# One language-model block on one core: symbol comparison per token column in quarters, query rows by a product of their own, residual copies inside attention

**Trace summary.** One profiled execution on the slowest core, in us unless ns is written; L12 is line 12 of the kernel. 1 busy time (PEld: TensorE's weight loads), 2 busy tenths in 40 slices (PEclk: granted clock), 3 DMA queues, 4 the chain that ended last, 5 costly groups with the idle time before them and its releaser, 6 DMA issues.

```text
span 104.0 us, 1441 instructions
## 1 busy us (share of the span) xinstructions
PE 85.4 (82%) x435; PEld 67.6 (65%) x435; DVE 58.5 (56%) x174; ACT 55.4 (53%) x120; POOL 32.5 (31%) x65
## 2 busy tenths in 40 slices
PE   0081998499699995379999999999999999989940
PEld 0051437467499983369777777777777776779940
DVE  0998569688989555628809113404041329259870
ACT  0757814689998412213934564645556563118750
POOL 6963130039999624400000005415050505000000
PEclk9999999999999999955569999999999999999999
DMA  0589999090000000000000000000000000003774
GB/s 5 67 294 403 323 290 276 21 378 28 0 9 0 0 0 0 0 0 0 0 0 0 6 0 0 0 0 0 0 0 0 6 0 0 0 3 106 297 275 129
DMA packets 8168, 7.59 MB, mean 73 GB/s; under 512 B 1441, under 2 KB 6241, under 8 KB 8033
## 3 DMA queue, kind: packets, MB, share of 16 engines
q1 hardware_dynamic: 7440, 7.41, 22.5%
q10 hardware_dynamic: 720, 0.10, 0.6%
HBM read 5.40 MB, written 2.11 MB: 72 GB/s over the span
## 4 chain that ended last, share of the span: by engine, by line
PE 70%; DVE 15%; ACT 4%; issue 4%; DMA 3%; POOL 1%; DVEq 0%
PE ps L1214 20%; PE ps L1133 8%; PE ps L1299 7%; PE ps L1203 6%; PE ps L1204 6%; PE ps L1205 5%; PE ps L1047 4%; PE ps L1092 3%; DMA ends_i<-in_end_ids 3%; DVE closest L842 2%; PE ps L1226 1%; ACT hn_t L573 1%; PE ps L1107 1%; PE ps L1118 1%; ACT L638 1%
## 5 line engine op out<-in xcount | busy, mean ns | idle before, releaser
L657 ACT ACTIVATE w_f<-ps,ffn_cols 128x384 f32<-128x384 f32 x32 | 18.2, 580 | 15.9 <-PE ps L1205 15.9
L1214 PE MATMUL ps<-w_f 128*128 128x384 f32 x64 | 26.0, 496 | 0.0
L1203 PE MATMUL ps<-hn_hi,w_hi 128*128 128x384 f32 (+2 forms) x35 | 21.4, 613 | 1.4 <-DVE hn_lo L888 1.2
L513 POOL TENSOR_TENSOR acc<-acc,term 128x384 f32<-128x384 f32 x6 | 8.6, 1439 | 34.3 <-DVE term L973 34.3
L973 DVE SCALAR_TENSOR_TENSOR term<-ps,ffn_cols,gate_bc 128x384 f32<-128x384 f32 (+2 forms) x9 | 5.1, 571 | 22.8 <-PE ps L1214 15.9
L1204 PE MATMUL ps<-hn_lo,w_hi 128*128 128x384 f32 (+2 forms) x35 | 12.8, 366 | 0.0
L1205 PE MATMUL ps<-hn_hi,w_lo 128*128 128x384 f32 (+2 forms) x35 | 12.7, 364 | 0.0
L1214 PEld LDWEIGHTS ps<-w_f 128*128 128x128 f32 x64 | 11.8, 193 | 0.9
L1203 PEld LDWEIGHTS ps<-hn_hi,w_hi 128*128 128x128 f32 x35 | 7.8, 222 | 5.8 <-DVE hn_lo L888 1.3
L1204 PEld LDWEIGHTS ps<-hn_lo,w_hi 128*128 128x128 f32 x35 | 7.9, 227 | 3.8 <-issue 0.3
L461 POOL TENSOR_TENSOR w_lo<-w_f,w_hi 128x512 fp32r<-128x512 f32 x8 | 10.0, 1276 | 0.0
(11 more groups left out here) (185 smaller groups left out, 134.1 us busy)
## 6 DMA issues: line engine op xcount, KB each, us to landing
w_f<-in_w SPq DMA_DIRECT2D x4, 512.0 KB, 7.0
w_f<-in_w SPq DMA_DIRECT2D x8, 256.0 KB, 6.9
out_y<-w_f SPq DMA_DIRECT2D x6, 256.0 KB, 2.6
cls_all<-cls_dram SPq DMA_DIRECT2D x1, 1024.0 KB, 4.3
out_y<-w_f SPq DMA_DIRECT2D x4, 128.0 KB, 2.3
wm_sb<-in_wm ACTq DMA_DIRECT2D x1, 64.0 KB, 2.4
emb<-in_weight SPq DMA_DIRECT2D x1, 32.0 KB, 2.8
ffn_cols<-in_ffn_columns ACTq DMA_DIRECT2D x1, 24.0 KB, 5.2
```

Of the source, the lines that this page charges most:

```text
L513: G.tensor_tensor(acc[:], acc[:], term[:, e % 2], ALU.add).then_inc(acc_ready, 1)
L657: nc.scalar.activation(hid[:, e % 2, f], ps[:, n % 4, 0:ROWS], ACT.Gelu, bias=b1_col[:, e, f:f + 1]).then_inc(gelu_ready, 1)
L1203: M(dst, w1_hi[:, e, c], hn_hi[:, rows], start=True, stop=False)
L1214: M(ps[:, 4 + e % 2, 0:ROWS], w2_f[:, e, f], hid[:, e % 2, f], start=(f == 0), stop=(f == FT - 1)).then_inc(down_done, 1)
```

**Old kernel.**

| what | value |
|---|---|
| median of 3 runs | 105.89 us (105.58 to 107.15) |
| profiled execution, its own time | 105.69 us |
| its span, first to last instruction | 104.0 us |
| outside the span | 1.7 us |
| busy in the span: PE, DVE, ACT, POOL | 85.4, 58.5, 55.4, 32.5 us |
| chain that ended last, share by engine | PE 70%, DVE 15%, ACT 4%, issue 4%, DMA 3% |

**Computes.**

```
h = tok(weight, x, end_ids)                       # weight[x] + carried end vector
h = h + attn(layernorm(h)):                       # 8 heads of 16
      Q = xn . Wq, K = xn . Wk  (one number per head and row), V = xn_h @ Wv_h
      P = softmax(-(Q - K)^2 / 4);  heads = P V;  heads @ Wm + input
h = h + ffn(layernorm(h)):                        # 8 experts, top 2 by router, exact gelu
      x + sum over chosen experts of gate * (gelu(hn W1 + b1) W2 + b2)
```

**Change tried.**

- The comparison for `hot_sym` is laid out with the token column outside and batch row and symbol inside, and reads the f32 tokens and the 64 symbol numbers directly: `iota_sym` (L687) and `x_b` (L532) go. It is made in four quarters of 4 columns (512 values), at four places of DVE's order, and the count products follow in four groups of four; the transposes of `xn` stand behind the third group.
- `gather` moves behind the scans on DVE, and the transpose of the partition results to the head of PE's order, ahead of the embedding products.
- The query rows get a product of their own (same operands as the key product, bank 4), ahead of it; ACT's copy and DVE's rest (`query_side`) come before the keys.
- `xn_twice` goes from DVE to ACT; the two head masks (`head_of_row`, `half_of_row`) go to the program's beginning; residual coefficients go behind the first `closest`, and the three residual copies between ACT's squares. Four of ACT's eight `w1_hi` copies (L544) stay where they were; the others stand between its new steps.
- The third key spread on DVE comes ahead of the first `closest`; the transpose of class ids goes into bank 2 and comes earlier, and the first turned product waits for its copy.

```diff
-        iota_sym = (prob_flat[:, 0:SYM * B * J // 2].bitcast(BF16)
-                    .rearrange("p (c t) -> p c t", c=SYM))
-        hot_sym = (prob_flat[:, SYM * B * J // 2:SYM * B * J].bitcast(BF16)
-                   .rearrange("p (c t) -> p c t", c=SYM))
+        hot_sym = (prob_flat[:, 0:SYM * B * J // 2].bitcast(BF16)
+                   .rearrange("p (j b c) -> p j b c", j=J, b=B))
...
-            act.wait_ge(xf_ready, 1)
-            nc.scalar.activation(x_b[:], x_f[:].rearrange("p b j -> p (b j)"), ACT.Copy).then_inc(xb_ready, 1)
...
-            for e in range(E):
-                high_w1(e)
...
-            for i in range(NT):
-                residual_base(i)
+            for e in range(4):
+                high_w1(e)
+
+            act.wait_ge(xnt_ready, 1)
+            nc.scalar.activation(xn_twice[:], ps[:, BK_XNT, 0:CLS].rearrange("p (s c) -> p s c", s=STATES).unsqueeze(2)
+                                 .to_broadcast([P, STATES, 2, SYM]), ACT.Copy).then_inc(twice_ready, 1)
+            high_w1(4)
+            act.wait_ge(queryrow_done, 1)
+            nc.scalar.activation(query_side[Q_HI:Q_LO + H].rearrange("p (b q) -> p b q", b=B),
+                                 ps[Q_HI:Q_LO + H, BK_QUERY, 0:CLS].unsqueeze(1).to_broadcast([Q_LO + H - Q_HI, B, CLS]),
+                                 ACT.Copy).then_inc(query_split, 1)
+            high_w1(5)
             act.wait_ge(clsrow_done, 1)
...
+            nc.scalar.activation(cls_row[:], ps[0:B * J, BK_CLS, 0:P], ACT.Copy).then_inc(clsrow_ready, 1)
+            high_w1(6)
+            high_w1(7)
...
-            for n in range(2, 5):
-                squares(n)
+            squares(2)
+            residual_base(0)
+            squares(3)
+            residual_base(1)
+            squares(4)
             spread_near(0)
+            residual_base(2)
...
-            def hot_symbols(b):
-                half = slice(b * J, (b + 1) * J)
-                V.tensor_tensor(hot_sym[:, :, half], x_b[:, half].unsqueeze(1).to_broadcast([P, SYM, J]),
-                                iota_sym[:, :, half], ALU.is_equal).then_inc(hot_ready, 1)
...
+            def hot_symbols(q):
+                c = slice(q * J // 4, (q + 1) * J // 4)
+                block = [P, J // 4, B, SYM]
+                V.tensor_tensor(hot_sym[:, c], x_f[:].rearrange("p b j -> p j b")[:, c].unsqueeze(3).to_broadcast(block),
+                                iota_row[:].unsqueeze(1).unsqueeze(1).to_broadcast(block), ALU.is_equal).then_inc(hot_ready, 1)
...
+            dve.wait_ge(query_split, 1)
+            V.tensor_tensor(query_side[Q_LO:Q_LO + H].rearrange("p (b q) -> p b q", b=B),
...
             spread_keys(0)
-            query_low()
             spread_keys(1)
+            spread_keys(2)
             closest_keys(0, 0)
-            spread_keys(2)
+            residual_coefficients()
...
+            def emit_counts(q):
+                pe.wait_ge(hot_ready, q + 1)
+                for j in range(q * J // 4, (q + 1) * J // 4):
+                    mm = M(ps[0:B * STATES, BK_CNT, 128:128 + B * SYM], hot_code[:, j].rearrange("p b s -> p (b s)"),
+                           hot_sym[:, j].rearrange("p b c -> p (b c)"), start=(j == 0), stop=(j == J - 1))
+                return mm
...
+            pe.wait_ge(h0_ready, 2)
+            M(ps[:, BK_QUERY, 0:CLS], kq, xn_t[:, 0:CLS], start=True, stop=True).then_inc(queryrow_done, 1)
             M(ps[:, BK_KEY, 0:CLS], kq, xn_t[:, 0:CLS], start=True, stop=False)
+            pe.wait_ge(cls_ready, 1)
+            nc.tensor.transpose(ps[0:B * J, BK_CLS, 0:P], cls[:].rearrange("p b j -> p (b j)"),
+                                ident[:]).then_inc(clsrow_done, 1)
             pe.wait_ge(penalty_ready, 1)
...
+                elif n == 0:
+                    pe.wait_ge(clsrow_ready, 1)
                 elif n == 1:
-                    pe.wait_ge(h0_ready, 2)
+                    pe.wait_ge(query_split, 2)
```

More of the change, by code:

```diff
@@ L741, in moments @@
                 settle()
-            dve.wait_ge(h0_ready, 1)
-            for i in range(2):
-                V.bn_stats(stats[:, i], h0[:, i]).then_inc(moments_done, 1)
             dve.wait_ge(carry_done, 1)
@@ L753, in _ @@
             step(V.tensor_tensor(state[:], final[:], no_end[:], ALU.mult))
+            settle()
+            codes = [P, J, B, STATES]
+            V.tensor_tensor(hot_code[:], state[:].rearrange("p b j -> p j b").unsqueeze(3).to_broadcast(codes),
+                            iota_code[:].unsqueeze(1).unsqueeze(1).to_broadcast(codes), ALU.is_equal).then_inc(code_ready, 1)
+            dve.wait_ge(h0_ready, 1)
+            for i in range(2):
+                V.bn_stats(stats[:, i], h0[:, i]).then_inc(moments_done, 1)
             dve.wait_ge(moments_done, 2)
@@ L776, in _ @@
                             ALU.mult).then_inc(kq_ready, 1)
+            hot_symbols(2)
+            dve.wait_ge(rstd_ready, 1)
+            for i in range(2):
+                V.tensor_scalar(xn[:, i], h0[:, i], mv[:, i, 0:1], rstd[:, 1, i:i + 1], ALU.subtract,
+                                ALU.mult).then_inc(xn_ready, 1)
+            hot_symbols(3)
             dve.wait_ge(wv_in, 16)
@@ L1038, in _ @@
                                 ident[0:B, 0:B]).then_inc(carry_done, 1)
[L1040 to L1049 removed]
+            pe.wait_ge(h0_ready, 1)
+            embed(2).then_inc(h0_done, 1)
+            pe.wait_ge(code_ready, 1)
+            for q in range(3):
+                emit_counts(q)
+            for i in range(2):
+                pe.wait_ge(xn_ready, i + 1)
+                xt = nc.tensor.transpose(ps[:, BK_XNT, i * P:(i + 1) * P], xn[:, i], ident[:])
+            xt.then_inc(xnt_done, 1)
+            emit_counts(3).then_inc(countrow_done, 1)
             pe.wait_ge(xnt_ready, 1)
```

81 lines of the change are left out of this document (22 added, 59 removed).

**Outcome.** The edit saved 3.0% of the run time.

The changed kernel takes 102.88 us (median of 4 runs, 102.09 to 103.37), the kernel before in the same comparison 106.14 us (4 runs, 105.58 to 107.15): a ratio of 0.970, 95% interval 0.965 to 0.975. The profiled execution of the changed kernel took 103.02 us, its span is 101.0 us (before: 105.69 and 104.0). Medians and ranges here are of all runs; the ratios leave out runs over 1.5% above the fastest of the same kernel.

What follows compares the result with a forecast made beforehand. Short dependent steps bound the first 20 us, then nearly unbroken TensorE work. Of 3.1 us won at the first direct product, 2.6 pass attention: 105.69 - 2.6 = 103.1 profiled, 103.3 against the median; range 101.2 to 105.1, the forecast itself 102.5 to 104.2.

Steps and rivals of the forecast that it cites:

- Start: Preparation up to the partition scans: steps moved away, scans at about 4.85, 0.7 earlier; carry copy at 7.57 instead of 8.18.
- The end: Whole kernel: attention's 2.6 us gain reaches the end, 103.1 for the profiled execution, taken as 0.20 below the median.
- Comparisons: Symbol comparison on VectorE: 0.70 a quarter, between 0.35 and 0.75; the start's gain is lost, `xn` at 10.87 against 10.73.
- Count products: TensorE: 0.11 each instead of some 0.22, `xn_t` at 12.30, `count_row` at 13.37 instead of 14.62, 1.25 off.
- Keys and queries: Behind `count_row`: keys at 15.13 instead of 16.94, first `key_side` at 15.88, first direct product at 16.6, 3.1 off.
- Attention: Three copies added to ScalarE's squares: twelfth square at 25.9 against 28.47, VectorE's fourth shift at 26.4, 2.6 off.
- The clock rivals: Half-clock stretch from 44 to 54 us: the clock returns sooner (99.8, chance 0.12) or stays low longer (106.4, chance 0.07).
- a sign of being wrong in the prediction's own terms: Half-clock stretch behind the second norm: longer or shorter than 10 us by more than 2 would show the prediction wrong.
- Each us of it costs about half a us: Half-clock stretch: price read from a pair of passes that took 1.28 there against 0.65 later.
- sooner: Half-clock stretch: the clock stays up or returns earlier, 7 of 10 us saved, 3.5 more, 99.8; chance 0.12.
- later: Half-clock stretch: the clock returns at 57.6 instead of 51.4, time 106.4, slower; chance 0.07.
- The comparisons on the path: Rival for the symbol comparison: about 1.1 us a quarter instead of 0.70, 1.3 of the 2.6 lost, 104.6; chance 0.15.

Runs made afterwards that it cites:

- e6_bf16: Changed kernel with the symbol comparison reading a bf16 copy of the tokens made by ScalarE, layout and quarters kept: 103.22 us (one run).
- e1_strided: Changed kernel with the symbol laid outermost again, so count products read values 32 apart; quarters and order kept: 103.51 us, ratio 0.977 to the kernel before.
- e5_resid_late: Changed kernel with the three residual copies moved out of ScalarE's squares to later places: 102.50 us, ratio 0.966 to the kernel before.
- e12_keep_clock: Kernel with late residual copies plus eleven unread products in TensorE's waits of the routing stretch: 100.47 us, ratio 0.943 to the kernel before.
- e5b_resid_late: The same kernel as e5_resid_late, run again beside the unaltered changed kernel (102.69 us): 101.93 us, ratio 0.960 to the kernel before.
- e9_pool: Late residual copies, third tile's statistics and coefficients moved later, key, query and value weight constants made on GpSimd: 103.30 us, ratio 0.976 to the kernel before.
- e10_pool_coefs: As e9_pool, but the two residual coefficient operations made on GpSimd behind its second root: 102.21 us, ratio 0.961 to the kernel before.

**Why the prediction was right, and where it was off.**

The forecast was 103.3 us, measured 102.88, within its own range. The mechanism held; that the numbers lie as close as they do is in part luck (*Start*, *The end*). The steps:

- *Start.* Scans at 4.96 (4.85 forecast), the carry copy at 7.47 (7.57). Right in time, by luck in the reason: `carry_row` was done at 6.80, not 7.03, and not the first quarter but the embedding products on TensorE, until 7.17, held the carry.
- *Comparisons.* 0.65 and 0.68 a quarter (0.70), `xn` at 10.86 (10.87): the gain of the start is lost again there, as forecast. But the root was done at 10.63 (10.87 forecast); VectorE's quarters, held to be "nothing to speak of", set `xn`, and cost 0.2. Right in size; of the reason for the 0.70 only half was named (`e6_bf16`).
- *Count products.* 0.11 each, `xn_t` at 12.24 (12.30), `count_row` at 13.30 without a wait (13.37). Right; `e1_strided` shows the layout as the cause, worth 0.5 at the first direct product and 0.4 (0.3 forecast) behind it. One reading on the way was not right: the 0.32 that gave the 0.11 was called "at the same clock level", but it stands in the half-clock stretch, and the record shows full clock at the count products. The pace fits all the same; why is among what stays open.
- *Keys and queries.* Query copy done by 14.24 (14.3), keys at 15.24 (15.13), first `key_side` at 16.01 (15.88), first direct product at 16.62 (16.6), third at 18.24 (18.0). Right. The undone parts rank what was one sum: residual copies 1.92, three of VectorE's instructions 0.88, layout 0.51, the query product 0.49. These make 3.80 with 3.06 to explain, so they overlap; how is not shown. The quarters themselves, the new places of `gather` and of the transposes, and the third key spread were not undone by themselves.
- *Attention.* Here a term was mis-sized: "19.15 + 5.98 - 0.4 + 1.2 = 25.9". From 19.26 the twelfth square came after 6.36, not 6.75, at 25.62, so more of ScalarE's idle time was used than I took, and the fourth shift won 2.80 instead of 2.6. The three copies still cost; `e5_resid_late` sets 0.57 on them, half of what they take, and with them late the fourth shift won 3.4.
- *The end.* The span is 3.0 shorter: 2.75 carried to the gather, and 0.27 that the gather took less, which is no part of the change. The half-clock stretch came 3.0 earlier and was as long as before in the profiled run. The profiled execution won only 2.67, since 2.0 of it lie outside the span (1.7 to 2.4 in the four runs) and not 1.7: that 103.02 meets the 103.1 forecast for it is two errors that cancel.
- *The clock rivals.* Neither decided the change, but both were priced wrong. In two of the ten runs of the changed kernel (103.62 and 103.58, at 0.925 and 0.927) the clock was low for some 15 us by the mean clock, a sign of being wrong in the prediction's own terms; they cost less than 1 us. "Each us of it costs about half a us" was read from a pair of products; the runs give a third of that. In three runs of `e12_keep_clock` the 10.2 us at half clock were gone, and their median, 99.81, lies 1.8 below that of the five runs of `e5b_resid_late` with such a stretch (101.63): 0.18 a us. The runs of the kernel before say the same: with a mean granted clock of 0.94 to 0.95 their median is 105.72 (14 runs), with 0.926 to 0.929 it is 106.48 (20 runs); the second kind spends some 4 us more at half clock (0.947 less 0.928, twice that share of a span of 104), so 0.19 a us. By 0.18 the rival "sooner" gives 102.0 instead of 99.8, and "later" 104.4, which is not slower at all.
- *The comparisons on the path* fell in size (0.68, not 1.1); the mechanism is there with its 0.2 at `xn`.

That scatter matters for reading the variants: `e1_strided` to `e9_pool` differ in medians by parts of a us that also contain how many of their runs had the longer stretch. Compared at the same clock, the change is worth 105.72 - 102.69 = 3.0 us (8 runs of the changed kernel with 0.94 to 0.95); the rest of the 3.26 would fit a longer stretch in some of the four runs before, but the clock is on record for one of them alone, the profiled one.

What stays open: why the stretch at half clock is 10 us in some runs of one kernel and about 14 in others, and why the record shows 2.4 GHz over products at half pace in early attention. Neither was tried by itself.

**What to carry to other kernels.**

Follow one path through the timelines of all engines: the largest of the parts that were undone was three copies nobody needed yet, standing on ScalarE ahead of one that VectorE and then TensorE waited for. What is moved out of preparation still has to be paid where it lands; look for a real wait there, not for a stretch that seems less busy. And price a half clock by runs with and without it, not by the pace of its products, since waits and other engines hide most of it.

**What was not expected of the hardware.**

- *Small VectorE operations beside GpSimd.* 0.15 became 0.68 and 1.30 us while GpSimd ran 1.25-us subtractions, and `e10_pool_coefs` took that back. The Trainium skill (SBUF — State Buffer, "Who interferes with whom") has the mechanism, a pair of ports shared by the two engines and locked by whoever holds it, for a VectorE operation with two inputs in SBUF, and for a `tensor_scalar` in one of its two-port modes. The trace agrees, to about 0.1 us at the ends (which mode `base_scale` took, it doesn't show), and shows that even three values a row wait for a whole GpSimd operation.
- *Eleven unread products keep the clock.* In the waits that they fill it stays at 2.4 GHz. They delay nothing that the first expert shows (40.16 against 40.10), and are worth 1.5 us in the median.
